# Layer 1 attention: the softmax weights are transposed in 32 by 32 blocks by VectorE and DMA instead of on TensorE

**Profile.** One profiled execution on the slowest core, in us unless ns is written; L12 is line 12 of the kernel. 1 busy time (PEld: TensorE's weight loads), 2 busy tenths in 40 slices (PEclk: granted clock), 3 DMA queues, 4 the chain that ended last, 5 costly groups with the idle time before them and its releaser, 6 DMA issues. The chain is left out here.

```text
span 2186.0 us, 45039 instructions
## 1 busy us (share of the span) xinstructions
PE 2129.5 (97%) x14656; PEld 1868.8 (85%) x14656; DVE 1502.5 (69%) x4832; ACT 1067.4 (49%) x2791; POOL 739.6 (34%) x656
## 2 busy tenths in 40 slices
PE   7899999998999999999999999999999999999998
PEld 5677777766899999999999999999999997888886
DVE  5466666665777778777777777778787895333336
ACT  6888887883444434444445345444444443222222
POOL 5454454422323333324324324234233235110011
PEclk9999999999999999999999999999999999999999
DMA  2121101123500000000000001001000000100002
GB/s 92 40 69 49 48 10 38 39 78 114 229 0 20 30 0 19 29 0 19 29 0 19 29 0 47 1 0 48 0 0 19 0 0 30 30 22 26 19 19 77
DMA packets 19833, 73.06 MB, mean 33 GB/s; under 512 B 2624, under 2 KB 3136, under 8 KB 17600
## 3 DMA queue, kind: packets, MB, share of 16 engines
q1 hardware_dynamic: 19776, 72.36, 9.3%
HBM read 55.57 MB, written 16.78 MB: 33 GB/s over the span
## 5 line engine op out<-in xcount | busy, mean ns | idle before, releaser
L1640 ACT ACTIVATE kept_rows<-kept_rows,a_nmax 128x128 f32<-128x128 f32 (+1 forms) x512 | 227.4, 446 | 63.1 <-DVE a_nmax L1734 61.9
L986 DVE CUSTOM_DVE_ANT_0 kept_weights<-bank,kept_mask 128x256 f32<-128x256 f32 (+1 forms) x512 | 152.1, 353 | 126.7 <-issue 79.5
L1654 ACT ACTIVATE kept_turned_q<-kept_rows 128x256 fp32r<-128x256 f32 x126 | 52.8, 419 | 362.7 <-POOL kept_rows L1453 362.7
L1453 POOL TENSOR_TENSOR kept_rows<-kept_rows,kept_weights 128x512 f32<-128x512 f32 x126 | 163.6, 1298 | 190.4 <-DVE kept_weights L49 190.4
L1848 POOL TENSOR_TENSOR kept_weights<-kept_weights 128x256 f32<-128x256 f32 x63 | 46.6, 740 | 511.3 <-DVE kept_weights L49 511.3
L26 PE MATMUL bank<-a_XT_hi,kept_Wq_lo 128*128 (+1 forms) x768 | 214.4, 279 | 0.0
L25 PE MATMUL bank<-a_XT_lo,kept_Wq_hi 128*128 (+1 forms) x768 | 214.4, 279 | 0.0
L24 PE MATMUL bank<-a_XT_hi,kept_Wq_hi 128*128 (+1 forms) x768 | 214.4, 279 | 0.0
L24 PE MATMUL bank<-a_Wo_hi,kept_turned_q 128*128 128x512 f32 x512 | 206.8, 404 | 0.0
L25 PE MATMUL bank<-a_Wo_lo,kept_turned_q 128*128 128x512 f32 x512 | 201.2, 393 | 0.0
L26 PE MATMUL bank<-a_Wo_hi,a_o_lo 128*128 128x512 f32 x512 | 200.5, 392 | 0.0
(11 more groups left out here) (352 smaller groups left out, 6612.9 us busy)
## 6 DMA issues: line engine op xcount, KB each, us to landing
kept_stage<-w_attn SPq DMA_DIRECT2D x7, 1536.0 KB, 6.1
kept_stage<-w_attn SPq DMA_DIRECT2D x8, 1024.0 KB, 4.8
kept_raw<-w_ffn SPq DMA_DIRECT2D x8, 513.0 KB, 3.5
kept_rows<-xT SPq DMA_DIRECT2D x8, 512.0 KB, 5.7
l_X<-x SPq DMA_DIRECT2D x8, 512.0 KB, 3.9
x<-l_X SPq DMA_DIRECT2D x16, 256.0 KB, 2.0
x2T_hi<-kept_stage SPq DMA_DIRECT2D x8, 512.0 KB, 4.3
x2T_lo<-kept_stage SPq DMA_DIRECT2D x8, 512.0 KB, 5.2
```

What stands on the lines that cost most here:

```text
L986: dve.tensor_tensor_reduce(t, src, msk, -SCALE, BIG, ALU.add, ALU.min, nmax[:, st, j:j + 1]).then_inc(masked, 1)
L1453: eng.tensor_tensor(q32[:, hs, :], q32[:, hs, :], tmp[:, hs, :], ALU.add).then_inc(q_rot, 1)
L1640: act.activation(t, t, ACT.Exp, bias=nmax[:, j:j + 1], scale=-1.0, accum_out=rsum[:, j:j + 1]).then_inc(exp_done, 1)
```

**Starting point.**

| what | before |
|---|---|
| median of 3 runs | 2187.3 us (2185.9 to 2188.39) |
| the profiled execution | 2187.78 us, span 2186.0 us |
| TensorE busy | 2129.5 us, 97% |
| VectorE busy | 1502.5 us, 69% |
| ScalarE busy | 1067.4 us, 49% |
| GpSimd busy | 739.6 us, 34% |
| moved by DMA | 73.06 MB, mean 33 GB/s |
| TensorE, VectorE, ScalarE, GpSimd busy from 1100 to 1160 us | 60.00, 47.67, 27.07, 20.85 us |
| TensorE busy, granted clock from 540 to 560 us (the start of layer 1 attention) | 16.15 of 20 us, 0.76 |

**Task.**

```python
q = (x @ wq).reshape(B, T, H, HD).transpose(0, 2, 1, 3)
k = (x @ wk).reshape(B, T, KV, HD).transpose(0, 2, 1, 3)
v = (x @ wv).reshape(B, T, KV, HD).transpose(0, 2, 1, 3)
q = q * cos + _rotate_half(q) * sin
k = k * cos + _rotate_half(k) * sin
...
scores = jnp.einsum('bhtd,bhsd->bhts', q, k) * (1.0 / np.sqrt(HD))
scores = jnp.where(mask, scores, -jnp.inf)
att = jax.nn.softmax(scores, axis=-1)
out = jnp.einsum('bhts,bhsd->bhtd', att, v)
out = out.transpose(0, 2, 1, 3).reshape(B, T, H * HD)
return out @ wo
```

**Change tried.** VectorE transposes the scaled weights within blocks of 32 by 32 into a buffer of 128 by 1536 in SBUF; one DMA writes it to DRAM (768 KB), and four read it back with the blocks in their transposed places, 1536 bytes at a time, into the buffer of the low parts. ScalarE rounds it into the high parts and VectorE subtracts, one step later than before; the matmuls with the values read it block by block, also one step later, and two slots of V and later waits go with that. The last of the 64 steps is still transposed by TensorE. Four of the eight scalings of a step go from VectorE to ScalarE. The small score matmuls wait for the rotated queries alone, and the low parts are waited for behind them. The programs of ScalarE, VectorE and GpSimd are written out without loops. The high part of the output weights is made in two halves at two places, and the splitting of a group's other weights moves to the last step of the group before. The loads of x and of Y are spread over the first steps.

```diff
-        V = tuple(turned_q[:, i * S:(i + 1) * S].rearrange("p (t d) -> p t d", t=TT) for i in range(2))
+        V = (tuple(turned_q[:, i * S:(i + 1) * S].rearrange("p (t d) -> p t d", t=TT) for i in range(2)),
+             tuple(q[0][:, 2 * i:2 * i + 2, 0:P] for i in range(2)))
         p = rows_t[:, HG * S:HG * S + 3 * HG * P].rearrange("p (h t) -> p h t", h=HG)
         pT = pair("pT", [P, 3 * HG * P])
+        BL, NB = 32, 3 * HG
+        p_sent = blocks.rearrange("p (s c q) -> p c s q", s=P // BL, c=NB)
+        p_lines = p_blocks.rearrange("(a s) (b r) -> b s a r", s=BL, b=P // BL)
+        pT_by_block = tuple(t[:].rearrange("p (a c q) -> p c a q", a=P // BL, c=NB) for t in pT)
...
+            def blocks_out(m):
+
+                sp.wait_ge(p_turned, 3 * m + 3)
+                if m > 0:
+                    sp.wait_ge(pT_in, 64 * m)
+                sp.dma_start(p_blocks, blocks).then_inc(p_out, 16)
+
+            def blocks_in(m):
+
+                sp.wait_ge(p_out, 16 * m + 16)
+                if m > 0:
+                    sp.wait_ge(o_done, 2 * m)
+                for i in range(P // BL):
+                    dst = pT[1][i * BL:(i + 1) * BL, :].bitcast(F32).rearrange("p (a r) -> p a r", a=P // BL)
+                    sp.dma_start(dst, p_lines[i]).then_inc(pT_in, 16)
+
+            def load_qkv(g):
                 sp.wait_ge(wo_lo, g)
                 sp.dma_start(raw, wa[:, g, 0:KV + QO]).then_inc(raw_in, 16)
+
+            def load_wo(g):
                 sp.wait_ge(wkv_lo, g)
                 sp.wait_ge(wq0_lo, g)
                 sp.wait_ge(wq1_lo, g)
                 sp.dma_start(raw[:, 0:QO], wa[:, g, KV + QO:]).then_inc(raw_in, 16)
-            sp.wait_ge(ffn_in, 32)
+
+            def load_xT(b):
+                sp.wait_ge(x2T_stored, 32 * (b + 1))
+                if b > 2:
+                    sp.wait_ge(xt_in, 32 * (b - 2))
+                for half, src in zip(XT, (x2T_hi, x2T_lo)):
+                    sp.dma_start(half[:, b - 2].bitcast(F32), src[:, b]).then_inc(xt_in, 16)
+
+            def load_y(b):
+                if b > 0:
+                    sp.wait_ge(y_in, 16 * b)
+                sp.dma_start(Y[:, TT * b:TT * b + TT], x2[:, TT * b:TT * b + TT]).then_inc(y_in, 16)
+
+            load_xT(2)
+            sp.dma_start(raw[:, 0:QO], wa[:, 0, KV + QO:]).then_inc(raw_in, 16)
+            for m in range(STEPS - 1):
+                blocks_out(m)
+                blocks_in(m)
+                if m + 3 < B:
+                    load_xT(m + 3)
+                if 2 * m < B:
+                    load_y(2 * m)
+                    load_y(2 * m + 1)
+                if m % B == 2 and m // B + 1 < G:
+                    load_qkv(m // B + 1)
+                if m % B == B - 1:
+                    load_wo(m // B + 1)
+            sp.dma_start(raw1[:], w_ffn[:, 0, 0:raw1.shape[1]]).then_inc(xt_in, 16)
+            sp.dma_start(b2[:], b2_row.partition_broadcast(P)).then_inc(xt_in, 16)
+            sp.wait_ge(xt_in, XT_LOADS + 32)
...
-                pe.wait_ge(k_lo, m + 1)
-                pe.wait_ge(q_lo, 2 * m + 2)
-                pe.wait_ge(pT_lo, 3 * m)
+                pe.wait_ge(k_rot, m + 1)
+                pe.wait_ge(q_rot, 2 * m + 2)
+                pe.wait_ge(masked, 8 * m)
                 for h in range(HG):
                     mm = pe.matmul(bank[:, SQ0, h * P:(h + 1) * P], q32[:, h, 0:P], k32[:, 0:P], start=True, stop=True)
                 mm.then_inc(s_done, 1)
+                pe.wait_ge(k_lo, m + 1)
+                pe.wait_ge(q_lo, 2 * m + 2)
                 for h in range(HG):
                     mm = product(pe, bank[:, S0 + h // 2, h % 2 * S:(h % 2 + 1) * S],
...
-            def values(m, last=False):
+            def values(m, slot, by_block=True):
+                v = V[slot]
                 pe.wait_ge(v_lo, m + 1)
                 for i in range(2):
                     pe.wait_ge(pT_lo, 3 * m + 1 + i)
-                    if not last:
-                        pe.wait_ge(q_parts, 2 * m + 3 + i)
-                    product(pe, bank[:, Q0 + i, :], halves(V, slice(None), 0), halves(pT, slice(None), slice(i * 512, i * 512 + 512)),
-                            True, False)
+                    if not isinstance(m, int) or m < STEPS - 2:
+                        pe.wait_ge(q_parts, 2 * m + 5 + i)
+                    if by_block:
+                        x = tuple(t[:, 4 * i:4 * i + 4] for t in pT_by_block)
+                        out = bank[:, Q0 + i, :].rearrange("p (c a q) -> p c a q", c=4, q=BL)
+                    else:
+                        x = halves(pT, slice(None), slice(i * 512, i * 512 + 512))
+                        out = bank[:, Q0 + i, :]
+                    product(pe, out, halves(v, slice(None), 0), x, True, False)
...
 
-            def step(n, b, g, g_rows):
+            def step(n, b, g, g_rows, odd):
                 if not isinstance(n, int) or n >= 2:
                     scores(n - 1)
                 project(n, b, g)
-                turn(n - 1)
+                if not isinstance(n, int) or n >= 3:
+                    rows(n - 3, g_rows)
                 if not isinstance(n, int) or n >= 2:
-                    rows(n - 2, g_rows)
-                values(n - 1)
-
...
+                    values(n - 2, odd)
+
+            step(1, 1, 0, 0, 1)
+            step(2, 2, 0, 0, 0)
+            step(3, 3, 0, 0, 1)
+            with pe.Fori(2, B // 2) as i:
+                step(2 * i, 2 * i, 0, 0, 0)
+                step(2 * i + 1, 2 * i + 1, 0, 0, 1)
             with pe.Fori(1, G) as g:
...
+                step(g * B, 0, g, g - 1, 0)
+                step(g * B + 1, 1, g, g - 1, 1)
+                step(g * B + 2, 2, g, g - 1, 0)
+                step(g * B + 3, 3, g, g, 1)
+                with pe.Fori(2, B // 2) as i:
+                    step(g * B + 2 * i, 2 * i, g, g, 0)
+                    step(g * B + 2 * i + 1, 2 * i + 1, g, g, 1)
             scores(STEPS - 1)
+            rows(STEPS - 3, G - 1)
+            values(STEPS - 2, 0)
+            turn(STEPS - 1)
             rows(STEPS - 2, G - 1)
-            turn(STEPS - 1)
-            values(STEPS - 1, last=True)
+            values(STEPS - 1, 1, by_block=False)
...
-            def softmax(m):
+            def softmax(m, slot, wo=None):
                 act.wait_ge(v_turned, m + 1)
-                if not (isinstance(m, int) and m == 0):
-                    act.wait_ge(o_done, 2 * m)
-                act.activation(V[0], bank[:, KVB, 0:S].rearrange("p (t d) -> p t d", t=TT), ACT.Copy).then_inc(v_hi, 1)
+                if not isinstance(m, int) or m >= 2:
+                    act.wait_ge(o_done, 2 * m - 2)
+                act.activation(V[slot][0], bank[:, KVB, 0:S].rearrange("p (t d) -> p t d", t=TT), ACT.Copy).then_inc(v_hi, 1)
+                if wo is not None:
+                    split_wo(wo, 1)
                 for j in range(2 * HG):
...
+            def normalised(m):
+                act.wait_ge(rinv_done, 2 * m + 1)
+                for h in range(HG):
+                    t = p[:, h, 2 * P:3 * P]
+                    act.activation(t, t, ACT.Copy, scale=rinv[:, h:h + 1]).then_inc(p_ready, 1)
...
-            def turned(m):
+            def blocks_high(m):
+                act.wait_ge(pT_in, 64 * m + 64)
+                if not (isinstance(m, int) and m == 0):
+                    act.wait_ge(o_done, 2 * m)
                 for i in range(3):
-                    act.wait_ge(p_turned, 3 * m + 1 + i)
-                    if i == 0 and not (isinstance(m, int) and m == 0):
-                        act.wait_ge(o_done, 2 * m)
+                    c = slice(4 * i, 4 * i + 4)
+                    act.activation(pT_by_block[0][:, c], pT_by_block[1][:, c].bitcast(F32), ACT.Copy).then_inc(pT_hi, 1)
+
...
 
-            def step(n):
+            def step(n, odd, split=None, wo=None):
+                if n >= 3:
+                    outputs(n - 3)
+                softmax(n - 1, 1 - odd, (n - 1) // B if (n - 1) % B == 2 and n > B else None)
+                projected(n)
+                normalised(n - 1)
                 if not isinstance(n, int) or n >= 2:
-                    outputs(n - 2)
-                softmax(n - 1)
-                projected(n)
+                    blocks_high(n - 2)
                 keys(n)
-                if isinstance(n, int) and n == 1:
-                    turned(n - 1)
-                    queries(n, 0)
-                else:
-                    queries(n, 0)
-                    turned(n - 1)
+                if split is not None:
+                    split_qkv(split)
+                queries(n, 0)
                 queries(n, 1)
-
...
+                if wo is not None:
+                    split_wo(wo, 0)
+
+            for n in range(1, STEPS):
+                b, g = n % B, n // B
+                step(n, n % 2, split=g + 1 if b == B - 1 and g + 1 < G else None, wo=g if b == 2 and g > 0 else None)
+                if n == 1:
```

(241 more changed lines are left out.)

1 line of the change is left out of this document (removed).

**Estimate beforehand.** A loop from score matmuls through VectorE and GpSimd was to bound layer 1 attention at about 19.4 us a step, cutting TensorE's possible 80 us to 62 times 0.65 us, 40 us, with start and drain cancelling: 2147 us, range 2112 to 2172.

**After the run.** Run time went down by 0.97%.

The kernel takes 2165.44 us, median of 4 runs (2163.67 to 2168.91), against 2186.97 us for the kernel before: a ratio of 0.9903, 95% interval 0.989 to 0.9915, or 21.5 us less. The forecast was 2147 us. The profiled execution took 2163.67 us, span 2161.9 us.

What follows compares the result with a forecast made beforehand.

Steps and rivals of the forecast that it cites:

- a loop over VectorE and GpSimd: Layer 1 attention: score matmuls, VectorE's masking, scaling and query rotation, GpSimd's last addition, next score matmuls; limits the step to about 19.4 us.
- TensorE's own 80 us: Layer 1 attention: twelve transposes removed, 1.23 us a step plus perhaps 0.1 us restart, over 62 steps, giving 2107 us alone.
- the prices: VectorE ahead of the queries: three subtractions about 2.1 us, three block transposes 1.8 us; four scalings, 1.24 us, leave.
- 3.6 us of slack: Before the change, GpSimd's addition ended at 1153.78 and the next score matmuls began at 1157.40; the shorter step takes 1.3 us.
- 20.06 us for the step before: Layer 1 attention: one step of 64, read as the distance between two like VectorE instructions.
- forecast of 19.4 us after: Layer 1 attention: step length after the change, set by the loop through VectorE and GpSimd.
- its gain of 0.65 us a step: Layer 1 attention: time won per step, taken 62 times for 40 us.
- a few tenths added for the low halves: Layer 1 attention loop: low halves of the queries, still owed to the large score products, add a few tenths of a us.
- the 40 us forecast: Layer 1 attention: whole gain, 62 times 0.65 us, leading to 2147 us.
- start and drain: Loads of x, spread out, may give 3 us at the start; the longer drain at the end takes it back.
- The strongest rival of the prediction: Block transposes or their GpSimd contention cost three times the estimate: step 23 us, kernel some 2370 us; no separate chance given.
- The other half of that rival: Block transposes' contention with GpSimd for SBUF costs three times the estimate, adding 3.6 us to the 19.4 us step.

**Why the prediction was right in kind and too high in gain.**

**The main cause.** A step, measured from one subtraction for V on VectorE to the next, took 19.87 us before. Without its twelve transposes TensorE's own step is 18.60 us, 1.27 us less, some 79 us over the stage. The kernel gained 21.5 us, mainly because the change put three block transposes, 1.81 us, on VectorE ahead of the rotation of the next queries, and the next scores and V wait for these through GpSimd and ScalarE. That loop takes 19.13 us. With the rotation moved ahead of the transposes, and all else as in the change, the step was 18.60 us and the kernel took 2128.5 us instead of 2165.4 us. With the transposes shrunk to 32 columns and the order kept, which leaves most of the transposed weights out, the step was again 18.60 us and the kernel took 2122.4 us in its one run. So 37 us of the missing gain is order, not work.

**The loop, forecast and found.** The prediction said that removing the transposes would make a loop over VectorE and GpSimd the limit, before TensorE's own 80 us were won. This was right, and so, nearly, were the prices: transposes 1.81 us for three against 1.8 us, subtractions out of SBUF 1.81 us against 2.1 us. It closed the loop at TensorE's score matmuls, with 3.6 us of slack before. The trace shows another way back that ends later: ScalarE, whose program is in order, first rounds the last queries (it waits for GpSimd until 1117.02), then copies two outputs, then V, and VectorE takes V up only at 1118.81. The small scores, which it needs too, ended at 1118.27, half a microsecond earlier, so the way over TensorE had time to spare. The loop adds up without TensorE: 15.55 us from V's subtraction at 1099.68 to the end of the query rotation on VectorE at 1115.23 (3.62 us of it the block subtractions and transposes), 1.79 us to ScalarE's rounding, 1.79 us to the next V, together 19.13 us. Before, ScalarE still waited 2.58 us for TensorE at this place, a microsecond less slack than the 3.6 us that the prediction read off the other way. A run shows that ScalarE is on the loop: with the output weights' high part in one piece ahead of those copies, those steps went from 20.07 to 21.03 us and the kernel to 2170.5 us.

**The step, mis-sized from a boundary.** The prediction took 20.06 us for the step before. The two rows it read lie on both sides of a group's boundary; between V's subtractions the usual step is 19.87 us. Its forecast of 19.4 us after was too long by 0.27 us, the base by 0.19 us, so its gain of 0.65 us a step was close to the 0.74 us of the usual step. Part of that is luck: the loop was closed at the wrong engine, and a slack read a microsecond too large stood against subtractions priced 0.3 us too high and a few tenths added for the low halves. The usual step alone would have given more than the 40 us forecast, 0.74 us times 62 being 46 us.

**What it left out.** Three terms of the sum failed. First, start and drain were set against each other, 3 us for 3 us. The first interval is indeed 3.1 us shorter (17.61 us instead of 20.75 us; with the loops of the kernel before written out and nothing else changed it was 19.92 us), but the end takes 8.6 us longer: from the last subtraction for V to the end of the span 399.5 us instead of 390.9 us. Of this, 7.7 us stands between that subtraction and the first matmul of the feed-forward part (27.3 against 19.6 us), as long as one more round of output rows and values on TensorE, from 1109.16 to 1116.82 in a usual step. That the round is the reason is read from the trace, where TensorE is busy for 24.9 us of this stretch against 17.8 us; no run tried it. Second, the last four steps also hold the layer norm's statistics and scaling on VectorE. Before, they fitted into its slack (19.86 us); now such a step takes 20.7 us or more, 3.5 us over the four against before and 6.4 us against the usual step. Even with the query rotation ahead of the transposes they take 19.9 us: there VectorE's amount of work counts beside its order, since smaller transposes brought them to 19.2 us. Third, ScalarE's half of the output weights lies on the loop in seven steps, 0.94 us each, 6.6 us.

**The sum.** 62 usual steps give 46 us, and the first interval 3.1 us more. Off go 6.6 us for the output weights, 6.4 us for the last four, 8.6 us for the drain, and about 3 us for group boundaries and two longer steps. That leaves 24 us, as the profiled spans show (2186.0 to 2161.9 us); the medians are 21.5 us apart.

**What did not matter.** The transfers: the kernel without them, with one more wait of VectorE on itself, was slower, 2176.2 us, and the 0.18 us that the wait added is nearly the 0.20 us by which its step grew. The Trainium skill states in "SBUF — State Buffer", section "SBUF: two separate sides", that DMA and the engines do not contend for SBUF; this run agrees. The written-out programs: 2186.2 us against 2186.8 us. The strongest rival of the prediction, transposes at three times the price of a copy, fell: a transpose of 128 by 512 took 676 ns, a subtraction of that shape 679 ns. The other half of that rival, contention with GpSimd, is seen in one instruction (740 ns before, 2431 ns after), but nothing waited for it, and GpSimd's additions of the query rotation stayed at 1.3 us. The Trainium skill states in "VectorE: DVE Perf Modes", section "The three transpose paths", that VectorE's transpose turns only blocks of 32 by 32; the kernel is laid out for that, which is why it has the transfers, and the times of the runs neither show nor contradict it.

**Open.** Whether the spread loads of x and Y bring anything was not tried alone. The window from 540 to 580 us held 28.21 us of VectorE's work before and 29.77 us after, which does not tell the loads from the shorter first step. Not shown either is what the last 0.9 us of the longer end are.

**What to carry to other kernels.**

When work leaves the engine that sets the pace, follow every in-order engine from its last input to the next step's first, and put moved work that nobody waits for soon behind what the next step waits for; here the order alone was worth 37 us of 2165 us. Take a step's length from like rows in the middle of a group, and price the first and last steps by themselves: a deeper pipeline pays its extra round at the end. An engine with slack in usual steps may have none in those that carry extra work.

**What the runs showed of the hardware.**

GpSimd's subtraction for the keys' low part (128 by 256, both inputs in SBUF) took 740 ns before and 2431 ns after. The row starts at 1107.49, right behind the start of VectorE's three subtractions with both inputs in SBUF, and ends 0.6 us behind them:

```profile
1107.49 2.43 POOL L1964 TENSOR_TENSOR kept_turned_q<-kept_weights,kept_turned_q 128x256 fp32r<-128x256 f32 x1 [0.91 <-ACT kept_turned_q L1724]
```

It ended behind all three, not behind one. With the rotation moved ahead of the transposes, one such subtraction started at 1092.42, when the three were already running, and took 1.70 us; with the transposes shrunk to 32 columns it still took 2.42 us, so the transposes are not what it waited for. The Trainium skill, "SBUF — State Buffer", section "Who interferes with whom", says that such instructions share a port with GpSimd and that the later one blocks; the trace agrees, and adds that back-to-back instructions of VectorE leave no gap to slip in. It cost nothing here, since TensorE needs that low part only at 1118.39. The block transposes, with one input, went on beside GpSimd's last 0.6 us. A wait of VectorE on its own instructions just ahead cost 0.18 us (1.99 instead of 1.81 us from the first of three subtractions to the first transpose).
